# Placing the first batch's attention prologue, the buffers and the copies' queues in a kernel of three recurrent layers and one cross-attention

### Which function is being tuned?

```python
...
B, Tt, D = hidden_states.shape
Ta = audio_kv.shape[1]
scale = HEAD_DIM ** (-0.5)
a = _layer_norm(audio_kv, ln_gamma, ln_beta)
Q = (hidden_states @ Wq.T).reshape(B, Tt, HEADS, HEAD_DIM).transpose(0, 2, 1, 3)
K = (a @ Wk.T).reshape(B, Ta, HEADS, HEAD_DIM).transpose(0, 2, 1, 3)
V = (a @ Wv.T).reshape(B, Ta, HEADS, HEAD_DIM).transpose(0, 2, 1, 3)
scores = jnp.einsum('bhtd,bhsd->bhts', Q, K) * scale
mask = audio_attention_mask[:, None, None, :]
scores = jnp.where(mask, scores, jnp.float32(-jnp.inf))
attn = jax.nn.softmax(scores, axis=-1)
out = jnp.einsum('bhts,bhsd->bhtd', attn, V)
out = out.transpose(0, 2, 1, 3).reshape(B, Tt, D)
out = out @ Wo.T
return hidden_states + jnp.tanh(gate) * out
...
```

### Which lines change?

The first batch's context, mask, weights and x are loaded within steps 23 to 25 of the recurrent loop, and its norm and its projections except v5 to v7 are computed there; v5 to v7 go beside turns 0 to 2. For that k_part, ao0, ao1 and xq change places among the buffers, and each weight has its own semaphore. The key copies are issued by GpSimd, the query copies by SyncE as before, with a semaphore for each kind. For batches 1 to 3 the context's load is issued ahead of the last group's query copies; BESIDE is kept by turns, with some tiles in other turns. On ScalarE and VectorE the first batch's square, deviation, affine, centred, inverse, scaled, the parts of q0, k00, k01 and the copies of v0 to v4 stand at matching places of the steps (in step 23: the norm and q0; in step 24: k00, k01, v0 to v4; in step 25: the mask).

```diff
-BESIDE = {(0, 2): [(0, "k10")], (1, 0): [(0, "k11")], (1, 2): [(-1, "wo0")], (2, 0): [(-1, "wo1")], (2, 2): [(0, "q1")], (3, 0): [(-1, "wo2")],
-          (3, 2): [(-1, "wo3")], (4, 2): [(0, "k20")], (5, 2): [(0, "k21")], (6, 2): [(0, "q2")], (8, 0): [(0, "k30")], (8, 2): [(0, "k31")],
-          (9, 2): [(0, "q3")], (10, 2): [(1, "mean0"), (1, "mean1")], (11, 1): [(1, "var")], (11, 3): [(1, "rstd0"), (1, "rstd1")],
-          (12, 2): [(1, "k00")], (12, 3): [(1, "k01")], (13, 0): [(1, "q0")], (13, 2): [(1, "v0")], (13, 3): [(1, "v1")], (14, 0): [(1, "v2")],
-          (14, 1): [(1, "v3")], (14, 2): [(1, "v4")], (14, 3): [(1, "v5")], (15, 0): [(1, "v6")], (15, 2): [(1, "v7")]}
-FIRST = ["mean0", "mean1", "var", "rstd0", "rstd1", "k00", "k01", "q0"] + [f"v{n}" for n in range(ST)]
-PARTS = [f"{w}{e}{n}" for e in range(KT) for w, n in (("k", 0), ("k", 1), ("q", ""))]
+BESIDE = {0: [(0, "v5")], 1: [(0, "v6")], 2: [(0, "v7")], 4: [(0, "k10")], 6: [(0, "k11")], 8: [(0, "q1")], 10: [(-1, "wo0")], 14: [(-1, "wo1")],
+          16: [(0, "k20")], 18: [(0, "k21")], 22: [(0, "q2")], 26: [(-1, "wo2")], 30: [(-1, "wo3")], 32: [(0, "k30")], 34: [(0, "k31")], 38: [(0, "q3")],
+          42: [(1, "mean0"), (1, "mean1")], 46: [(1, "var")], 48: [(1, "q0")], 50: [(1, "rstd0"), (1, "rstd1")], 53: [(1, "k00")], 54: [(1, "k01")],
+          56: [(1, "v0")], 58: [(1, "v1")], 60: [(1, "v2")], 61: [(1, "v3")], 62: [(1, "v4")]}
+FIRST = ["mean0", "mean1", "var", "q0", "rstd0", "rstd1", "k00", "k01"] + [f"v{n}" for n in range(5)]
+PARTS = ["q0", "k00", "k01"] + [f"{w}{e}{n}" for e in range(1, KT) for w, n in (("k", 0), ("k", 1), ("q", ""))]
 def beside(n):
     if not 0 <= n < HEADS:
         return []
-    b, u, h = n // (TT * KT * HPT), n // HPT % (TT * KT), n % HPT
-    return [(b + off, name) for off, name in BESIDE.get((u, h), ()) if 0 <= b + off < B]
+    b, turn = n // (TT * KT * HPT), n % (TT * KT * HPT)
+    return [(b + off, name) for off, name in BESIDE.get(turn, ()) if 0 <= b + off < B]
...
-         "wv": (14320, SLOT), "wq": (16368, SLOT), "vals": (18416, ST * 384), "vals3": (21488, 2 * ST * P), "k_part": (23536, 2 * SK), "q_part": (25584, 2 * T),
-         "astd": (26608, SQ), "mx": (26864, 8), "den": (26880, 2 * HPT), "rden": (26888, HPT), "rb": (26896, 2 * P), "rt": (27152, P), "ay": (27504, KT * T), "ao0": (29552, KT * T),
-         "ao1": (31600, KT * T), "xq": (33648, KT * T), "probs": (48048, 4096)}
+         "wv": (14320, SLOT), "wq": (16368, SLOT), "vals": (18416, ST * 384), "vals3": (21488, 2 * ST * P), "q_part": (23536, 2 * T), "ao1": (24560, KT * T),
+         "astd": (26608, SQ), "mx": (26864, 8), "den": (26880, 2 * HPT), "rden": (26888, HPT), "rb": (26896, 2 * P), "rt": (27152, P), "ay": (27504, KT * T),
+         "k_part": (29552, 2 * SK), "xq": (31600, KT * T), "ao0": (33648, KT * T), "probs": (48048, 4096)}
...
-        at_loaded = sem("at_loaded")
+        at_loaded = {name: sem(f"at_{name}_loaded") for name in ("wk", "wq", "wv", "wo")}
...
-        side_loaded = [sem(f"side_loaded{n}") for n in range(2)]
+        k_laid, q_laid = [[sem(f"{w}_laid{n}") for n in range(2)] for w in "kq"]
...
+            def first_loads():
+                last = ITS - 1
+                sp.wait_ge(a_dve.sem, a_dve.at(last, "mix_g"))
+                sp.wait_ge(a_act.sem, a_act.at(last, "edge"))
+                for name in ("w2g1", "td2_1"):
+                    sp.wait_ge(a_ring.full, a_ring.full_at(last, name))
+                load_context(0)
+                sp.dma_start(view("wk"), a["at_w"][0]).then_inc(at_loaded["wk"], 16)
+                load_mask(0)
+            def next_loads():
+                last = ITS - 1
+                sp.wait_ge(b_ring.full, b_ring.full_at(last, "P4d"))
+                for name in ("g1", "r1", "k1"):
+                    sp.wait_ge(a_ring.full, a_ring.full_at(last, name))
+                sp.dma_start(view("wv"), a["at_w"][2]).then_inc(at_loaded["wv"], 16)
+                sp.wait_ge(b_ring.full, b_ring.full_at(last, "KT1"))
+                sp.dma_start(view("wq"), a["at_w"][1]).then_inc(at_loaded["wq"], 16)
+                sp.wait_ge(o_ring.full, o_ring.full_at(last, "O1"))
+                sp.wait_ge(x_stored, 16 * (ITS - UNITS_PER_LAYER + B + 1))
+                load_xq(0)
...
+                if b == ITS - 1:
+                    first_loads()
+                if b == ITS:
+                    next_loads()
                 if e >= 0:
                     store_x(e)
...
+                    side_by_side(0)
...
+            last_it, last = [weights[turn] for turn in range(len(weights)) if turn % NSLOT == 2][-1]
+            tiles, name = last_tile[last]
+            sp.wait_ge(tiles.full, tiles.full_at(last_it, name))
+            sp.dma_start(view("wo"), a["at_w"][3]).then_inc(at_loaded["wo"], 16)
             sp.wait_ge(x_stored, X_STORED)
-            load_context(0)
-            for n, name in enumerate(("wk", "wq", "wv", "wo")):
-                sp.dma_start(view(name), a["at_w"][n]).then_inc(at_loaded, 16)
-            sp.dma_start(lnp[:], a["at_ln"]).then_inc(at_loaded, 16)
-            sp.dma_start(gate[:, 0:1], a["gate"]).then_inc(at_loaded, 16)
-            load_xq(0)
-            load_mask(0)
-            side_by_side(0)
             for b in range(B):
                 side_by_side(KT * b + 1)
+                side_by_side(KT * b + 2)
                 if b:
                     store(b - 1)
-                side_by_side(KT * b + 2)
+                if b + 1 < B:
+                    load_context(b + 1)
                 side_by_side(KT * b + 3)
                 if b + 1 < B:
-                    load_context(b + 1)
                     load_xq(b + 1)
                     load_mask(b + 1)
                 load_ay(b)
...
+                if (b, name) == (0, "mean0"):
+                    pe.wait_ge(*a_ring.empty_at(ITS - 1, "g1"))
+                    pe.wait_ge(*a_ring.empty_at(ITS - 1, "w2g1"))
+                if b == 0 and name in ("k00", "q0", "v0", "wo0"):
+                    of = "w" + name[0] if name[0] != "w" else "wo"
+                    pe.wait_ge(at_loaded[of], 16)
...
-                    pe.wait_ge(side_loaded[group % 2], side_at(group))
+                    pe.wait_ge(k_laid[group % 2], side_at(group))
+                    pe.wait_ge(q_laid[group % 2], side_at(group))
+                if n == 0:
+                    pe.wait_ge(*b_ring.empty_at(ITS - 1, "N1"))
+                    pe.wait_ge(*o_ring.empty_at(ITS - 1, "O1"))
+                    pe.wait_ge(*c_ring.empty_at(ITS - 1, "fv1"))
...
-            pe.wait_ge(at_loaded, 6 * 16)
-            for name in FIRST:
-                batch_tile(0, name)
...
+                if has_e:
+                    feed(e, "fr", 1)
+                if s == ITS:
+                    batch_tile(0, "k00")
+                    batch_tile(0, "k01")
...
+                if has_c:
+                    norm_c(c, "s1")
+                if s == ITS:
+                    batch_tile(0, "v0")
...
+                    updates(b, 0, 2)
+                    updates(b, 0, 3)
+                if s == ITS - 1:
+                    batch_tile(0, "mean0")
+                    batch_tile(0, "mean1")
...
+                if has_c:
+                    norm_c(c, "m1")
+                if s == ITS:
+                    batch_tile(0, "v1")
...
+                if has_c:
+                    norm_c(c, "s2")
+                if s == ITS:
+                    batch_tile(0, "v2")
...
+                if has_c:
+                    norm_c(c, "i1")
+                if s == ITS:
+                    batch_tile(0, "v3")
+                    batch_tile(0, "v4")
...
+                    outputs(b, 3, 0)
+                    outputs(b, 3, 1)
+                if s == ITS - 1:
+                    batch_tile(0, "var")
...
+                    normed_back(b, 0)
+                    normed_back(b, 1)
+                if s == ITS - 1:
+                    batch_tile(0, "q0")
+                    batch_tile(0, "rstd0")
+                    batch_tile(0, "rstd1")
...
+            for group in range(GROUPS):
+                b, e = group // KT, group % KT
+                if group >= 2:
+                    pool.wait_ge(s_ring.full, s_ring.full_at(HPT * TT * (group - 1) - 1, "s"))
+                elif group == 1:
+                    pool.wait_ge(x_stored, X_STORED)
+                pool.wait_ge(*d_ring.empty_at(b, f"k{e}1"))
+                for g in range(HPT):
+                    for h in range(HPT):
+                        to, of = slice(AD * g, AD * g + AD), slice(AD * h, AD * h + AD)
+                        nc.gpsimd.dma_start(k_side[group % 2][to, h, :], k_part[of, K_PART[g], :]).then_inc(k_laid[group % 2], 16)
```

More of the change, by code:

```diff
@@ L429, in side_at @@
         def side_at(group):
-            return 16 * 2 * HPT * HPT * (group // 2 + 1)
+            return 16 * HPT * HPT * (group // 2 + 1)
         def squares(b, sh):
@@ L483, in load_vm @@
```

(383 more changed lines are left out.)

294 lines of the change are left out of this document (5 added, 289 removed).

### Where does the old version spend its time?

How to read it: one execution, slowest core, us unless ns; L and a number is a source line. 1 busy time by engine, 2 the same in 40 slices (tenths; PEclk the granted TensorE clock), 3 DMA queues, 4 the chain that set the end, 5 groups by cost and what they waited for, 6 DMA issues and landing times.

```text
span 3681.2 us, 74341 instructions
## 1 busy us (share of the span) xinstructions
PE 3449.4 (94%) x31664; PEld 2579.3 (70%) x31664; DVE 2645.1 (72%) x3721; ACT 1878.6 (51%) x2991; POOL 109.5 (3%) x204
## 2 busy tenths in 40 slices
PE   6889999999999999999999999997588898997998
PEld 4667777777777777777777777775446565565666
DVE  2778887888788888887888888876137466566466
ACT  1455545555555555555555455554146455555555
POOL 1000000000000000000000000000000000000000
PEclk8899999999999999999999999998799899999999
DMA  3113322223233223223233223221323214133222
GB/s 112 44 59 115 115 95 98 99 104 115 87 110 115 104 90 115 98 103 111 86 114 115 104 90 113 101 84 64 139 58 80 83 47 105 47 73 90 48 70 57
DMA packets 91912, 336.61 MB, mean 91 GB/s; under 512 B 16705, under 2 KB 37825, under 8 KB 65601
## 3 DMA queue, kind: packets, MB, share of 16 engines
q0 software_dynamic: 27648, 201.34, 15.1%
q1 hardware_dynamic: 63936, 130.52, 12.3%
HBM read 252.11 MB, written 16.78 MB: 73 GB/s over the span
## 4 chain that ended last, share of the span: by engine, by line
PE 82%; DVE 8%; ACT 3%; SPq 2%; issue 2%; DMA 2%; POOL 0%; ACTq 0%; DVEq 0%; POOLq 0%
PE psum L695 35%; PE psum L704 5%; PE psum L764 4%; PE psum L964 4%; PE psum L741 3%; PE psum L940 3%; PE psum L930 3%; PE psum L665 3%; PE psum L982 2%; PE psum L954 2%; SPq L547 2%; DVE rw L1531 2%; PE psum L945 2%; PE psum L936 2%; PE psum L676 1%
## 5 line engine op out<-in xcount | busy, mean ns | idle before, releaser
L695 PE MATMUL psum<-rw 128*128 128x256 f32 x6144 | 1429.4, 389 | 12.0 <-DVE rw L1369 7.2
L695 PEld LDWEIGHTS psum<-rw 128*128 128x128 f32 x6144 | 1174.8, 194 | 245.6 <-issue 75.2
L1531 DVE TENSOR_TENSOR rw<-rw 128x2048 f32<-128x2048 f32 x192 | 432.6, 2286 | 11.7 <-PE psum L764 11.1
L1707 DVE CUSTOM_DVE_ANT_0 psum<-psum,mem 128x1024 f32<-128x1024 f32 x256 | 313.5, 1225 | 113.9 <-PE psum L954 113.8
L1295 ACT ACTIVATE rest<-psum,mem 128x1024 f32<-128x1024 f32 x256 | 285.0, 1113 | 72.4 <-DVE mem L1707 70.5
L1414 DVE SCALAR_TENSOR_TENSOR rw<-psum,rw 128x256 f32<-128x256 f32 x480 | 199.2, 477 | 153.1 <-PE psum L665 98.6
L1084 ACT ACTIVATE rw<-psum 128x512 f32<-128x512 f32 x192 | 111.8, 595 | 328.6 <-PE psum L695 328.4
L964 PE MATMUL psum<-ident,rest 128*128 128x128 f32 x2048 | 273.2, 277 | 4.0 <-DVE mem L1677 3.8
L1122 ACT ACTIVATE rw<-psum 128x512 f32<-128x512 f32 x192 | 202.1, 1137 | 130.1 <-PE psum L741 128.4
L964 PEld LDWEIGHTS psum<-ident,rest 128*128 128x128 f32 x2048 | 237.4, 142 | 44.1 <-issue 13.5
L954 PE MATMUL psum<-side 128*128 128x512 f32 x512 | 212.0, 495 | 30.2 <-ACT rest L1295 22.7
(11 more groups left out here) (147 smaller groups left out, 4503.9 us busy)
## 6 DMA issues: line engine op xcount, KB each, us to landing
rw<-big_dram POOLq DMA_DIRECT2D x192, 1024.0 KB, 5.1
side<-mem SPq DMA_DIRECT2D x256, 128.0 KB, 2.4
rw<-xs_dram SPq DMA_DIRECT2D x32, 512.0 KB, 3.4
side<-mem SPq DMA_DIRECT2D x256, 64.0 KB, 2.0
rw<-rw SPq DMA_DIRECT2D x192, 64.0 KB, 3.1
xs_dram<-rw SPq DMA_DIRECT2D x24, 512.0 KB, 2.7
rw<-x_dram SPq DMA_DIRECT2D x16, 512.0 KB, 3.8
mem<-ctx_dram SPq DMA_DIRECT2D x4, 2048.0 KB, 7.9
```

What stands on the lines that cost most here:

```text
L695: last = mm(t[:, o * TC:(o + 1) * TC], big[:, k, P * m:P * m + P], src[:, k, 0:TC], start=k == 0, stop=k == KT - 1, skip_group_check=True)
L1531: state_dve.inc(tt(s_bd[:, half, :, :].rearrange("p c (h j) -> p c h j", h=4), own, place, ALU.mult), it, f"b{k}{half}")
L1707: maxima.inc(nc.vector.tensor_tensor_reduce(t, t, mbias.rearrange("p (a s) -> p a s", a=2), 1.0, 3.4e38, ALU.add, ALU.min, accum_out=mx[:, ...
```

### How fast was the old version?

| | before |
|---|---|
| median of 3 runs | 3674.67 us (3674.37 to 3686.33) |
| profiled execution, its own time | 3682.92 us |
| its span, first to last instruction | 3681.2 us |
| mean granted TensorE clock | 0.966 of full |
| TensorE busy | 3449.4 us (94%) |
| VectorE busy | 2645.1 us (72%) |
| ScalarE busy | 1878.6 us (51%) |
| GpSimd busy | 109.5 us (3%) |
| share of the chain that ended last | PE 82%, DVE 8%, ACT 3%, SyncE's queue 2%, DMA 2% |

### What was expected?

TensorE was taken to bound the kernel on both sides of the recurrence-attention seam, but not at it. The sum was 3674.7 - 62 (seam) - 31 (context's load) = 3582 us, range 3555 to 3614.

### What happened to the run time?

New time over old: 0.9691, so faster.

The changed kernel takes 3564.18 us (median of 4 runs, 3563.63 to 3567.3) against 3676.53 us of the kernel before on the same chip (4 runs, 3674.37 to 3686.33): ratio 0.9691, 95% interval 0.9677 to 0.9704, 112 us less.

What follows compares the result with a forecast made beforehand.

Steps and rivals of the forecast that it cites:

- The waits for the context: Attention, batches 1 to 3: context's load issued ahead of the query copies returns 31 of TensorE's 33.9 us in three waits.
- The seam gives 62: Last recurrent matmul to first scores, 91.0 us: about 80.7 leave, less some 2 to empty banks and 17 coming back.
- what comes back: Steps 23 to 25: the first batch's work moved there lengthens the recurrent path by 17 us in all.
- where 5 were allowed: Step 23: scaling and affine queue on VectorE and ScalarE before the last but one feed-forward drains its banks, 5 us.
- where 12 were: Last recurrent steps: keys ahead of the output product lengthen the path by 7 us, and the overflow adds a few.
- TensorE's free time was read as 18 us: From 2565.1 to 2635.8 us TensorE has some 18 us free; two key and five value tiles, 24 us, go there.
- The three value tiles left for the attention: Three of the seam's eight value tiles are not handed to steps 23 to 25: 10.3 us of the 91.0 stay.
- The danger named: GpSimd copies in attention: over 3 us each, 15 groups lose about 10 us each, 3732 us; slower by over 0.5% 0.02.

### Why the prediction landed in its range, 18 us above the measured time

The kernels run make a ladder from before to after. The four between the ends were timed in two sessions, in which the kernel before took 3679.9 and 3680.8 us; the change itself was timed where it took 3676.5. So the ladder adds up to 116 us where the change measured 112, and a step is uncertain by some 4 to 6 us:

| kernel | us | ratio to before | step |
|---|---|---|---|
| before | 3680 | 1 | |
| context's load of batches 1 to 3 ahead of the last group's copies | 3634.6 | 0.9881 | -45 |
| and tiles in their new turns (v5 to v7 beside the first scores), key copies on GpSimd | 3617.1 | 0.9829 | -17.5 |
| and the first mean waits for the context, not for all loads | 3604.3 | 0.9793 | -12.7 |
| and the first batch's loads within the recurrent steps | 3589.7 | 0.9756 | -14.6 |
| and its norm and projections there too: the change | 3564.2 | 0.9691 | -25.5 |

The main cause of the 112 us is twofold. At the seam between recurrence and attention the first batch's loads are hidden (27 us for the two rows of loads) and its work is half hidden (25.5 us). In the steady attention, the context's load no longer stands behind sixteen query copies (45 us). The new turns are the smaller rest (17.5 us).

The prediction's forecast of 3582 us was 62 us for the seam and 31 for the context's load. Both mechanisms are there. But the seam gave less than it said (53 us in the last three rows, and some 4 more in the row of the new turns), the load more (45), and the new turns stood in the sum at nothing. That it came within 18 us is in part luck, as the first error ran against the other two.

*The waits for the context, 33.9 us in three, priced at 31 us: right in mechanism, too small.* Moving that one load in the old kernel gave 45 us, moving it back in the new one cost 42. The 11.3 us of each wait were counted, not what the wait does to the matmuls behind it: 48 mean matmuls took 28.2 us behind waits and 21.1 us without. Waits and slow means are 33.9 + 7.1 = 41.0 us of the 45, so the low clock behind a wait is half of what was missing. The prediction gave the key copies' move to GpSimd a part in this; it had none that could be measured, as with them back on SyncE's queue the changed kernel took 3565.85 us.

*"The seam gives 62", of 91.0 us from the last recurrent matmul to the first scores.* The term for what comes back, the time by which the work lengthens the recurrence, was too small: taken as 17 us, it is 25.5 us against the kernel with the same work behind the last recurrent matmul. By the traces it is 24 to 27 us, 16 to 18 of them in step 23, where 5 were allowed, and 8 to 10 in steps 24 and 25, where 12 were. Step 23 was the misjudged one. Only scaling and affine were priced there, but more stood on its chain of waits: the means' 16 matmuls (8.7 us at a granted clock of 0.81) ran ahead of a feed-forward tile, the two subtractions of the mean (4.5 us on VectorE) ran ahead of the last scan, and q0 (5.4 us at a granted clock of 0.65, 3.4 at the full one), the spreading of the inverse deviation and the affine (5.8 us) ran ahead of the last but one feed-forward. How the 16 to 18 us split among these wasn't tried. In steps 24 and 25 TensorE's free time was read as 18 us, as short groups of matmuls were left out: it was busy for 56.4 of the 70.7 us between the start of the last but one feed-forward and the last recurrent matmul, so 14.3 were free. And the wait for loads at the seam was not 16.75 us, which is the last load's own time, but 24.0 us from the last recurrent matmul to the first mean; this did not enter the sum.

A comparison of the two profiled kernels alone hides this error. There the first scores start 67 us earlier, and less the 4.5 us of the next point that is 62, as forecast. But the profiled execution of before took 6 us more than its median, and these lie ahead of the scores: with only the context's load of the later batches moved, which changes nothing up to the first scores, the first maximum starts at 2721.7 us and not at 2727.4.

*The three value tiles left for the attention were charged 10.3 us.* They cost 4.5 us: turns 0 to 39 of the first batch went from 117.7 to 122.3 us, with TensorE busy 115.3 of the first 122.5 us in place of 107.2 of 118. In the other traces these turns took 117.3 us without the three tiles and 122.2 to 125.0 with them. So TensorE's idle time in the first turns took up a part of these tiles, which nobody had counted.

*Missing from the sum: the new turns.* Between the kernel with only the context's load moved and the one that has the new turns too, some 10 us of the 17.5 us step are the three value tiles that no longer stand ahead of the first scores (the first maximum starts at 2711.8 us and not at 2721.7). The rest lies behind them: from the first to the last maximum it is 876.3 us and not 882.5, with three more tiles inside. In batch 1, where the tiles are as many as before, it is 232.2 and not 236.7 us, and that is no idle time filled: TensorE idles 13.1 us in both and is busy for 219.1 in place of 223.6 us. With the old turns the granted clock fell once in that batch, to 0.57 over the 8 us from 3112 us on. With the new turns it stayed at 1.00 throughout that batch; in batch 2, and in batch 1 of the changed kernel, it fell once too, but to 0.79 over 8 us. Which of the moved tiles brings this about wasn't tried.

*The danger named, GpSimd too slow for 256 small copies, an issue of over 3 us:* an issue took 492 ns, the copies landed after 4.1 us, and no score waited for one. Right to name it, right to give it little.

### What carries over to other kernels?

Where one queue issues both a large load and many small copies, look at which event frees the load's buffer and put the issue right behind that: here such a move within the queue's program gave 45 of the 112 us. Price a wait of TensorE's by its length and by what its clock does to the matmuls behind it, here a fifth on top. Before hiding a prologue in an earlier stage, wait for each load by itself: here that alone brought 12.7 of the 27 us that hiding the loads brings. Where the work goes in, charge every instruction that stands ahead of that stage's critical chain in any engine's queue, not only the last ones. And take the time of a seam from more than one execution: here one profiled run was 6 us late by itself.

### What did the runs show of the hardware?

The granted clock fell to near 0.5 in waits of 11 to 27 us, and the 16 matmuls behind one took 8.7 to 10.1 us in place of 6.9 to 7.0. Queued one behind the other on one issuer's queue, a context load of 2048 KB landed 7.9 us behind its issue, while the weights and small loads issued up to 3 us behind it took 10 to 17 us: with 365 GB/s moved in that stretch, the first in the queue was served first. A copy of 128 KB within the chip's buffers took 4.1 us to land (median) from GpSimd's queue and 2.4 us from SyncE's; its issue took 0.49 us on GpSimd and 0.63 us on SyncE (10.02 us for 16).
